# First product of each VectorE block moved to its masks, shorter norm and routing per FFN tile, 1600 columns per block in heads with FFN

## Chip, cores and metric

The kernel runs on one core of one Trainium2 chip. The metric is the device time of one execution in microseconds; lower is better. The core has five engines that run their own instruction queues in order and meet only through semaphores: TensorE (PE: matmuls; PEld is its weight load), VectorE (DVE), ScalarE (ACT), GpSimd (POOL) and SyncE (SP: it issues the DMAs here).

## What is computed

One layer on x of shape (4, 1024, 128) in fp32: an attention block and a mixture of experts, each with a residual and a LayerNorm.

```python
Q, K, V = proj(x, Wq, bq), proj(x, Wk, bk), proj(x, Wv, bv)        # (4, 16 heads, 1024, 8)
for w in range(16):                                                # "wavelengths"
    m = cos(phase_modulators)[w]                                   # one factor per head
    s = einsum('bhqd,bhkd->bhqk', Q * m, K * m) / sqrt(8)
    s = s * cos(KERR * s * s)
    acc += softmax(s, -1) @ V * interference_weights[w]
x = layernorm(x + (acc / 16) @ Wo + bo)
p = softmax(x @ router_w + router_b)                               # 9 entries: 8 experts and "keep x"
gates = the two largest of p, the others 0
y = sum_e gates[e] * (gelu(x @ w1[e]) @ w2[e]) + gates[8] * x
out = layernorm(x + y)
```

A flag that the device works out (largest |Q| times largest |K|) chooses the path in which `cos(KERR * s * s)` is 1; only that path runs here. All 16 wavelengths of a head then share one score matrix and differ by a factor inside the exponential.

## The kernel before

There are 64 heads in all (4 batches of 16). For each head the shifted scores lie in SBUF as `scores` (128 x 8192: 8 key tiles of 1024 queries), and 16 waves follow, one for each wavelength. ACT takes the exponential of the scores into one of two slots of `ring` (L700), and PE multiplies with V and sums in PSUM (`weigh_values`, L825). ACT may write a slot when PE has released it (`slot_free`), so it can be up to two waves ahead of PE.

In the eight odd waves of a head ACT leaves the last columns out, and VectorE makes them with an exponential of its own, one **block** per odd wave: `EARLY_COLS` = 1664 columns in the first 16 heads, `LATE_COLS` = 1536 in the other 48. A block has these steps. In `exponents`: the bits `score * scale + base` as an integer (L980 on DVE; for blocks 2, 3, 5 and 6 on POOL, L659), the mantissa masked into the unused end of ring slot 1 (`mant`, L983) and the power of two masked into `vpower` (L984). In `polynomials`: three products of two tensors each, `probs = (mant + gamma) * probs` (L989), `mant = (mant + alpha) * mant` (L990), `probs = (mant + beta) * probs` (L992). PE then adds the `vpower` part (L832) and the `vprobs` part (L840) of the wave. All matmuls of a wave are cut at 512 columns and lie in four column groups of the array.

The order of work on each engine is written out by hand, by slots `at` = 0 to 15, one for each wave. `vector_head` (DVE) has in slot `at`: the row maxima of the next head (`reduce_max`, L952, two each in slots 0 to 3), `set_row` (L956, slot 5), the copies of the next scores out of PSUM (`copy_scores`, L962, two each in slots 6 to 9), `copy_numer` (L1005) and `normalise` (L1012 to L1017) for finished sums, and last in each slot, from slot 1 on, `blocks_of`: `exponents` of block (at+3)/2 in odd slots, `polynomials` of the same block in the even slot behind it (in slot 0 it comes ahead of the row maxima). A block is so made about three waves before PE needs it. PE's queue (`head_products`) has after wave `at` the matching matmuls: `max_tile` (L752) for the row maxima, each of which needs a PSUM buffer that DVE has read, `broadcast_rowmax` (L760), which needs all eight maxima, and `shifted_tile` (L789).

The last 48 heads are run as 24 pairs, and each pair also does the feed-forward part of one tile of 128 tokens. Part 1 (first head of the pair): projection, LayerNorm (`layer_norm`, slot 10), router logits (slot 13, `tile_part_one_vector`), and in waves 12 to 15 the hidden layer (`tile_slice`, 16 instructions after each wave, L882, copied out by `copy_hidden`, L1050). Part 2: ACT takes the softmax's exponential and Gelu after its wave 3 (L730, L732, with two table loads), DVE the routing in slot 4 (`tile_gates`, which calls `route`), PE the second product after waves 10 to 13 (L894), and DVE sums (L1061) and normalises in slot 15 (`tile_finish`, again `layer_norm`). Each small DVE step of these is passed through `then`, which counts a semaphore up and waits for it before the next step; a pair has `TILE_STEPS` = 54 of them. The last eight tiles follow after the last head (lines from L1438 on), with `layer_norm` and `route` for four tiles at once.

## Time and profile before

| | |
|---|---|
| median of 3 runs | 6813.72 us (6811.94 to 6815.97) |
| profiled execution | 6811.23 us, of which span of the trace 6809.5 us |
| ACT busy | 6640.2 us (98%) |
| DVE busy | 6137.6 us (90%) |
| PE busy | 6034.4 us (89%), weight loads 2327.2 us |
| POOL busy | 508.7 us (7%) |

All numbers of the profile are of one execution. An instruction's time runs from its start to its end; on one engine the next one can start a little before that end (about 0.1 us), so that sums of busy times are a little too high and the distance between two starts is the better price. The end of a matmul is modelled. "Idle before" is the time an engine did nothing ahead of an instruction, with what ended it.

### The profile page before, as it was taken

The numbers are of one execution on the slowest core, as the hardware profiler recorded it, in microseconds if no ns is written. First come the engines' busy times: TensorE is split into PE (matmuls) and PEld (weight loads), VectorE is DVE, ScalarE is ACT, GpSimd is POOL, SyncE is SP. The second block draws the span as 40 slices with busy tenths as digits, with TensorE's granted clock in tenths as the row PEclk, the third lists the DMA queues.
The fourth block names the chain that finished last, engine by engine and source line by source line (L and its number), as shares of the span: only waits on it lengthen the run. The fifth ranks groups of instructions, "written<-read, shape, count | busy, mean of one in ns | idle before, by whom it ended". The sixth has DMA issues, their size and how long they took to land.

```text
span 6809.5 us, 124518 instructions
## 1 busy us (share of the span) xinstructions
PE 6034.4 (89%) x48580; PEld 2327.2 (34%) x48580; DVE 6137.6 (90%) x6716; ACT 6640.2 (98%) x1209; POOL 508.7 (7%) x480
## 2 busy tenths in 40 slices
PE   8888888888989889899898898989899898989988
PEld 3333332332333333333333333333333333333336
DVE  8999999998999999999999999999999999999983
ACT  6999999999999999999999999999999999999993
POOL 0000100000000000000000000000000000000000
PEclk8999999999999999999999999999999999999999
DMA  2000000000101001001010010000010100100000
GB/s 62 5 3 5 5 3 5 5 3 7 31 23 31 22 26 31 20 26 31 22 29 23 23 31 21 26 27 24 26 32 20 30 23 23 31 21 26 27 20 36
DMA packets 127704, 150.90 MB, mean 22 GB/s; under 512 B 76704, under 2 KB 96032, under 8 KB 126880
## 3 DMA queue, kind: packets, MB, share of 16 engines
q1 hardware_dynamic: 122976, 140.57, 7.2%
q8 instruction: 437, 7.16, 0.4%
q10 hardware_dynamic: 4160, 2.10, 0.1%
q14 instruction: 131, 1.07, 0.1%
HBM read 132.14 MB, written 10.49 MB: 21 GB/s over the span
## 4 chain that ended last, share of the span: by engine, by line
ACT 49%; PE 28%; issue 14%; ACTq 5%; DVE 3%; DMA 0%; SPq 0%; DVEq 0%
ACT ring L700 48%; PE pv L825 19%; ACTq L697 4%; PE sc L882 2%; PE tr L850 2%; PE pv L840 2%; PE sc L752 1%; PE tr L1448 1%; PE sc L1438 1%; ACT tile_h L732 1%; DVE ring L990 1%; ACTq L698 1%; ACT L732 0%; PE sc L789 0%; DVE vprobs L989 0%
## 5 line engine op out<-in xcount | busy, mean ns | idle before, releaser
L700 ACT ACTIVATE ring<-scores 128x6656 f32<-128x6656 f32 (+2 forms) x1023 | 6425.6, 6372 | 18.9 <-PE pv L825 12.7
L825 PE MATMUL pv<-ring,vh 128*32 128x512 f32 x29696 | 3940.3, 626 | 697.4 <-ACT ring L700 693.1
L825 PEld LDWEIGHTS pv<-ring,vh 128*32 128x32 f32 x29696 | 1003.1, 114 | 3212.0 <-issue 2036.0
L832 PE MATMUL pv<-vpower,vlast 128*32 128x512 f32 (+1 forms) x3328 | 966.4, 569 | 0.0
L992 DVE SCALAR_TENSOR_TENSOR vprobs<-ring,vprobs 128x1536 f32<-128x1536 f32 (+1 forms) x512 | 917.3, 1792 | 17.6
L989 DVE SCALAR_TENSOR_TENSOR vprobs<-ring,vprobs 128x1536 f32<-128x1536 f32 (+1 forms) x512 | 914.5, 1786 | 19.7 <-issue 10.3
L990 DVE SCALAR_TENSOR_TENSOR ring<-ring 128x1536 f32<-128x1536 f32 (+1 forms) x512 | 913.4, 1784 | 0.0
L659 POOL TENSOR_SCALAR vprobs<-scores,tile_small 128x1536 int32<-128x1536 f32 (+1 forms) x256 | 403.5, 1576 | 6061.8 <-DVE vprobs L992 3256.4
L952 DVE TENSOR_REDUCE rowmax<-sc 128x1 f32<-128x1024 f32 x512 | 601.5, 1217 | 58.4 <-PE sc L752 55.9
L962 DVE COPY scores<-sc 128x1024 f32<-128x1024 f32 (+1 forms) x504 | 591.5, 1215 | 8.7 <-PE sc L789 8.7
L840 PE MATMUL pv<-vprobs,vlast 128*32 128x512 f32 (+1 forms) x3328 | 533.4, 567 | 0.0
L983 DVE TENSOR_SCALAR ring<-vprobs 128x1536 int32<-128x1536 int32 (+1 forms) x512 | 497.8, 972 | 20.8 <-POOL vprobs L659 9.9
L984 DVE TENSOR_SCALAR vpower<-vprobs 128x1536 int32<-128x1536 int32 (+1 forms) x512 | 495.9, 968 | 0.0
L850 PEld LDWEIGHTS tr<-fold,numer 128*128 128x128 f32 x3072 | 371.8, 191 | 324.2 <-issue 321.4
L850 PE MATMUL tr<-fold,numer 128*128 128x64 f32 x3072 | 424.5, 281 | 1.9 <-DVE numer L1005 1.9
L1005 DVE COPY numer<-pv 128x512 f32<-128x512 f32 x384 | 263.2, 685 | 121.6 <-PE pv L840 86.7
L752 PE MATMUL sc<-kt_,qt 8*128 8x512 f32 x2048 | 335.7, 641 | 26.3 <-DVE rowmax L952 26.2
L789 PE MATMUL sc<-qt,kt_ 9*128 9x512 f32 x2016 | 292.9, 640 | 2.3 <-DVE qt L956 2.3
L980 DVE TENSOR_SCALAR vprobs<-scores,scales_log 128x1536 int32<-128x1536 f32 (+2 forms) x256 | 263.4, 1029 | 7.8 <-DVE tile_z L1032 6.9
L832 PEld LDWEIGHTS pv<-vpower,vlast 128*32 128x32 f32 x3328 | 256.9, 110 | 37.0 <-issue 21.4
L1012 DVE RECIPROCAL recip<-tr 128x48 f32<-128x48 f32 (+1 forms) x192 | 80.7, 420 | 191.5 <-PE tr L850 191.5
L840 PEld LDWEIGHTS pv<-vprobs,vlast 128*32 128x32 f32 x3328 | 133.7, 110 | 305.8 <-issue 303.8
(186 smaller groups left out, 2757.4 us busy)
## 6 DMA issues: line engine op xcount, KB each, us to landing
tile_w<-in_L_ffn_w SPq DMA_DIRECT2D x192, 512.0 KB, 3.8
qt<-q_scratch SPq DMA_DIRECT2D x256, 36.0 KB
kt_<-k_scratch SPq DMA_DIRECT2D x256, 36.0 KB
ring<-in_L_ffn_w SPq DMA_DIRECT2D x2, 2048.0 KB, 11.4
ring<-in_L_attn_x ACTq DMA_DIRECT2D x4, 512.0 KB, 8.0
q_scratch<-ring SPq DMA_DIRECT2D x4, 512.0 KB, 5.1
k_scratch<-ring SPq DMA_DIRECT2D x4, 512.0 KB, 5.6
v_scratch<-ring SPq DMA_DIRECT2D x4, 512.0 KB, 5.4
```

The source lines that it names most:

```text
L700: nc.scalar.activation(ring[:, i % SLOTS, 0:cols], scores[:, bass.ds(n % 2, 1), :, :].rearrange("p o k s -> p (o k s)")[:, 0:cols], ACT.Ex ...
L825: last = nc.tensor.matmul(sums(g, begin, min(end, edge)), vh[:, buf, kt, window], ring[:, w % SLOTS, begin:min(end, edge)], start=(first a ...
L832: nc.tensor.matmul(sums(g, begin, end), vlast[:, buf, kt - KT + VTILES, 0, window], vpower[:, at, begin - edge:end - edge], start=False, s ...
L840: last = nc.tensor.matmul(sums(2 * qh + kt % 2, begin, end), vlast[:, buf, kt - KT + VTILES, 1, window], vprobs[:, at, begin - edge:end - ...
L850: last = nc.tensor.matmul(tr[:, 0, at * 2 * VC:(at + 1) * 2 * VC], numer[:, blk * P:(blk + 1) * P], fold[:, :], start=True, stop=True)
L952: nc.vector.tensor_reduce(rowmax[:, t:t + 1], sc[:, t % 2, :], axis=AX.X, op=ALU.max).then_inc(sc_free, 1)
L962: nc.vector.tensor_copy(scores[:, bass.ds(m % 2, 1), k, :].rearrange("p o s -> p (o s)"), sc[:, use % 2, :]).then_inc(sc_free, 1)
L983: nc.vector.tensor_scalar(mant.bitcast(I32), bits, MANTISSA, ONE, ALU.bitwise_and, ALU.bitwise_or).then_inc(vexp_step, 1)
L984: nc.vector.tensor_scalar(vpower[:, at, 0:cols].bitcast(I32), bits, EXPONENT, None, ALU.bitwise_and).then_inc(vexp_step, 1)
L989: nc.vector.scalar_tensor_tensor(probs, mant, EXP2_GAMMA, probs, ALU.add, ALU.mult).then_inc(vexp_step, 1)
L990: nc.vector.scalar_tensor_tensor(mant, mant, EXP2_ALPHA, mant, ALU.add, ALU.mult).then_inc(vexp_step, 1)
L992: nc.vector.scalar_tensor_tensor(probs, mant, EXP2_BETA, probs, ALU.add, ALU.mult).then_inc(vexp_step, 1)
```

## The change

1. In each block the first product (`probs = (mant + gamma) * probs`) is issued at the end of `exponents`, in the slot of the masks, and no longer at the start of `polynomials`. It waits for the masks by the same semaphore count as before. This holds for all 64 heads.
2. `layer_norm` and `route` of the tiles in pairs become `tile_norm` and `tile_route`: a Newton step has two instructions in place of three, epsilon and the factor -0.5 are one instruction, choosing the largest entry has four instructions in place of five, and the subtraction of the largest logit moves into the bias of ACT's exponential. 54 counted steps of a pair become 45. The last eight tiles keep the old functions.
3. `LATE_COLS` goes from 1536 to 1600: in each of the 384 blocks of the 48 later heads ACT makes 64 columns fewer and DVE 64 more. 1536 is three times 512, and 1600 is not a multiple: one main matmul then has 448 columns, and the `vpower` and the `vprobs` part have each one more matmul, of 64 columns.

```diff
+HALF_SEED = RSQRT_SEED - 2.0 ** 30 - 2.0 ** 22
...
-EARLY_COLS, LATE_COLS = 1664, 1536
+EARLY_COLS, LATE_COLS = 1664, 1600
...
+        def tile_norm(then, src, dst, dve):
+            stats, mv, half_, y_, t_ = t_norm
+            then(nc.vector.bn_stats(stats[:, 0, :], src))
+            apart(dve)
+            then(nc.vector.bn_aggr(mv[:, 0, :], stats[:, 0, :]))
+            then(nc.vector.tensor_scalar(half_, mv[:, :, 1], EPS, -0.5, ALU.add, ALU.mult))
+            then(nc.vector.tensor_scalar(y_.bitcast(I32), half_.bitcast(I32), -0.5, HALF_SEED, ALU.mult, ALU.add))
+            for _ in range(3):
+                then(nc.vector.scalar_tensor_tensor(t_, y_, y_, half_, ALU.mult, ALU.mult))
+                then(nc.vector.scalar_tensor_tensor(y_, t_, 1.5, y_, ALU.add, ALU.mult))
+            return nc.vector.tensor_scalar(dst, src, mv[:, 0, 0:1], y_, ALU.subtract, ALU.mult)
+
+        def tile_route(then):
+            lg, ex, pr, eq, oh, oh2, gates = (a[:, 0, :] for a in t_route)
+            m4, s4, r4 = t_four
+
+            def pick(dst, src):
+
+                then(nc.vector.tensor_reduce(m4, src, axis=AX.X, op=ALU.max))
+                then(nc.vector.scalar_tensor_tensor(eq, src, m4, rank[:, :], ALU.is_equal, ALU.mult))
+                then(nc.vector.tensor_reduce(m4, eq, axis=AX.X, op=ALU.max))
+                then(nc.vector.tensor_scalar(dst, eq, m4, None, ALU.is_equal))
+
+            then(nc.vector.tensor_reduce(s4, ex, axis=AX.X, op=ALU.add))
+            then(nc.vector.reciprocal(r4, s4))
+            then(nc.vector.tensor_scalar(pr, ex, r4, None, ALU.mult))
+            pick(oh, pr)
+            then(nc.vector.scalar_tensor_tensor(lg, oh, -2.0, pr, ALU.mult, ALU.add))
+            pick(oh2, lg)
+            then(nc.vector.tensor_tensor(oh, oh, oh2, ALU.add))
+            then(nc.vector.tensor_tensor(gates, oh, pr, ALU.mult))
...
-                nc.scalar.activation(t_ex, t_lg, ACT.Exp).then_inc(tile_exp, 1)
+                nc.scalar.activation(t_ex[:, 0, :], t_lg[:, 0, :], ACT.Exp, bias=t_four[0]).then_inc(tile_exp, 1)
...
             nc.vector.tensor_scalar(vpower[:, at, 0:cols].bitcast(I32), bits, EXPONENT, None, ALU.bitwise_and).then_inc(vexp_step, 1)
+            probs = vprobs[:, at, 0:cols]
+            dve.wait_ge(vexp_step, base + STEPS_OF[block] - 3)
+            nc.vector.scalar_tensor_tensor(probs, mant, EXP2_GAMMA, probs, ALU.add, ALU.mult).then_inc(vexp_step, 1)
 
         def polynomials(dve, m, block, cols):
             base, probs, mant = share(m, block), vprobs[:, block % VBUFS, 0:cols], ring[:, 1, KT * S - cols:KT * S]
-            dve.wait_ge(vexp_step, base + STEPS_OF[block] - 3)
-            nc.vector.scalar_tensor_tensor(probs, mant, EXP2_GAMMA, probs, ALU.add, ALU.mult).then_inc(vexp_step, 1)
+            dve.wait_ge(vexp_step, base + STEPS_OF[block] - 2)
...
-                layer_norm(then, tile_z[:, :], tile_x1[:, :], 1, t_norm, dve).then_inc(tile_x1_made, 1)
+                tile_norm(then, tile_z[:, :], tile_x1[:, :], dve).then_inc(tile_x1_made, 1)
...
-                then(nc.vector.tensor_reduce(t_four[0], t_lg, axis=AX.X, op=ALU.max))
-                nc.vector.tensor_tensor(t_lg, t_lg, wide(t_four[0], 1), ALU.subtract).then_inc(tile_logits_made, 1)
+                nc.vector.tensor_reduce(t_four[0], t_lg, axis=AX.X, op=ALU.max, negate=True).then_inc(tile_logits_made, 1)
...
-            route(then, t_route, t_four, 1)
+            tile_route(then)
...
-            layer_norm(then, tile_z[:, :], tile_out[:, :], 1, t_norm, dve).then_inc(tile_done, 1)
+            tile_norm(then, tile_z[:, :], tile_out[:, :], dve).then_inc(tile_done, 1)
...
-        TILE_STEPS = 54
+        TILE_STEPS = 45
```

## Rows read from the trace of the kernel before

**Rows 1.** The page, part 1: busy us, share of the span, instructions.

```profile
PE 6034.4 (89%) x48580; PEld 2327.2 (34%) x48580; DVE 6137.6 (90%) x6716; ACT 6640.2 (98%) x1209; POOL 508.7 (7%) x480
```

**Rows 2.** Windows: stretch, length, busy PE, PEld, DVE, ACT, POOL, clock, DMA, GB/s.

```profile
2830.88:3039.59 208.71, 187.28 (x1494) 71.11 (x1490) 190.55 (x219) 207.92 (x37) 15.06 (x14) 0.95 0.09 25
3039.59:3247.27 207.68, 188.77 (x1534) 71.99 (x1530) 192.20 (x220) 207.57 (x37) 15.06 (x14) 0.97 0.09 26
1790.67:6578.68 4788.01, 4320.04 (x34726) 1643.62 (x34718) 4399.09 (x5013) 4778.19 (x830) 347.10 (x322) 0.96 0.09 26
```

**Rows 3.** Waits of ACT, whole span: us in total, times, longest us.

```profile
ACT ring L700 <- PE pv L825: 12.7, 14, 8.0
ACT ring L700 <- PE pv L840: 4.1, 19, 0.3
```

**Rows 4.** Groups by line and shape, ACT: count, busy us, mean ns, idle before.

```profile
L700 ACT ACTIVATE ring<-scores 128x6656 f32<-128x6656 f32 x384 | 2206.2, 5745 | 4.5 <-PE pv L840 4.1
L700 ACT ACTIVATE ring<-scores 128x6528 f32 x120 | 676.5, 5637 | 0.0
```

**Rows 5.** Timeline of ACT in two late pairs: start, us, instruction, count, idle before.

```profile
2850.30 157.84 ACT L700 ACTIVATE ring<-scores 128x8192 f32<-128x8192 f32 x25 [0.30 <-PE pv L825]
3008.29 12.82 ACT L700 ACTIVATE ring<-scores 128x6656 f32<-128x6656 f32 x2 [0.15 <-PE pv L840]
3021.37 18.32 ACT L700 ACTIVATE ring<-scores 128x6656 f32<-128x6656 f32 x3 [0.26 <-PE pv L840]
...
3046.03 201.35 ACT L700 ACTIVATE ring<-scores 128x8192 f32<-128x8192 f32 x32
```

**Rows 6.** Groups by line and shape, DVE: a product and a mask at both widths.

```profile
L992 DVE SCALAR_TENSOR_TENSOR vprobs<-ring,vprobs 128x1536 f32<-128x1536 f32 x384 | 675.1, 1758 | 13.2
...
L983 DVE TENSOR_SCALAR ring<-vprobs 128x1536 int32<-128x1536 int32 x384 | 366.9, 956 | 18.6 <-POOL vprobs L659 9.9 <-issue 2.1
...
L992 DVE SCALAR_TENSOR_TENSOR vprobs<-ring,vprobs 128x1664 f32<-128x1664 f32 x128 | 242.2, 1892 | 4.4
...
L983 DVE TENSOR_SCALAR ring<-vprobs 128x1664 int32<-128x1664 int32 x128 | 130.9, 1022 | 2.2
```

**Rows 7.** Timeline of DVE, two steps of the routing one behind the other.

```profile
3061.36 0.17 DVE L509 TENSOR_TENSOR tile_small<-tile_small 128x9 f32<-128x9 f32 x1
3061.56 0.17 DVE L510 TENSOR_TENSOR tile_small<-tile_small,rank 128x9 f32<-128x9 f32 x1
```

**Rows 8.** Timeline of DVE, the three products of one block in slot 4.

```profile
2951.52 1.76 DVE L989 SCALAR_TENSOR_TENSOR vprobs<-ring,vprobs 128x1536 f32<-128x1536 f32 x1
2953.20 1.75 DVE L990 SCALAR_TENSOR_TENSOR ring<-ring 128x1536 f32<-128x1536 f32 x1
2954.98 1.76 DVE L992 SCALAR_TENSOR_TENSOR vprobs<-ring,vprobs 128x1536 f32<-128x1536 f32 x1
```

**Rows 9.** Waits of DVE in two late pairs (2830.88 to 3247.27): total us, times, longest.

```profile
DVE recip L1012 <- PE tr L850: 11.0, 7, 3.5
```

**Rows 10.** Timeline of PE, a whole even wave twice; then the window around the first.

```profile
2995.62 5.24 PE L825 MATMUL pv<-ring,vh 128*32 128x512 f32 x32 [2.17 <-ACT ring L700]
...
3010.29 3.64 PE L825 MATMUL pv<-ring,vh 128*32 128x512 f32 x32
...
2995.00:3001.00 6.00, 5.38 (x34) 1.37 (x34) 5.38 (x7) 6.00 (x2) 0.00 (x0) 0.72 0.00 1
```

**Rows 11.** Timeline of PEld: odd wave's first load and the load behind it, early, late.

```profile
1016.07 0.16 PEld L825 LDWEIGHTS pv<-ring,vh 128*32 128x32 f32 x8 [0.76 <-ACT ring L700]
...
1020.52 0.31 PEld L789 LDWEIGHTS sc<-qt,kt_ 9*128 9x128 f32 x8 [0.84 <-issue]
...
3016.74 0.16 PEld L825 LDWEIGHTS pv<-ring,vh 128*32 128x32 f32 x8
...
3021.17 0.52 PEld L882 LDWEIGHTS sc<-tile_x1T,tile_w 128*128 128x128 f32 x4 [0.84 <-issue]
```

**Rows 12.** Timeline of PE: the broadcast of the row maxima in part 1.

```profile
2949.80 2.05 PE L760 MATMUL sc<-ident,rowmax 128*128 128x128 f32 x16 [0.81 <-DVE rowmax L952]
```

## The prediction, made before the changed kernel was run

> **What bounds the kernel now.** I read the busy shares of the page first, then windows cut at ACT's router exponential, which gives one row for each late pair of heads, then ACT's waits, and last the timelines of ACT, PE and DVE in two pairs that follow each other. ACT is busy 98% of the span, DVE 90%, PE 89% [rows 1]. The windows say it more sharply: in a late pair of 207.68 us ACT is busy 207.57 us, DVE 192.20 and PE 188.77; the pair before it takes 208.71 us with ACT busy 207.92 [rows 2]. So ACT sets the pace nearly alone, and what a change is worth is the time it takes from ACT, as long as neither PE (which releases the ring slots) nor DVE (which makes the columns ACT leaves out) comes late. ACT waits for PE 14 and 19 times, 16.8 us in all; the longest, 8.0 us, is in the first head, which the change leaves at its width [rows 3]. The other 32 come to 8.8 us, and they don't lie evenly: one pair has waits of 0.30, 0.15 and 0.26 us, the next has 32 waves in a row without any [rows 5]. With the overlap that a wait also breaks (about 0.1 us each) such a pair costs 208.71 - 207.68 = 1.03 us more. Over the 23 periods of the long window the waits cost 4788.01 - 23 x 207.68 = 11.4 us [rows 2]. That is all ACT could win beyond shorter work of its own.
>
> Why only some pairs wait shows on PE. A whole even wave is 32 instructions in 3.64 us at the higher clock level (2.4 GHz), but 5.24 us for the one that starts at 2995.62, behind 2.17 us without work; the granted clock around it is 0.72, a mean of full and half (1.2 GHz) [rows 10]. It loses 1.6 us just ahead of waves 12 to 15 of part 1, where PE has the hidden layer as well and can't catch up: ACT's next waits (0.15, 0.26) are there [rows 5].
>
> **1600 columns, ACT's side.** The two shapes of the short activation give the price of a column: (5745 - 5637) / (6656 - 6528) = 0.844 ns [rows 4]. 48 heads x 8 blocks x 64 columns = 24,576 columns, **20.7 us** less on ACT. All of it lies on the path.
>
> **1600 columns, DVE's side.** A product costs (1892 - 1758) / 128 = 1.05 ns a column and a mask (1022 - 956) / 128 = 0.52 ns [rows 6]; the bits (on DVE in half of the blocks) I price like a mask. Per block 64 x (3 x 1.05 + 2 x 0.52 + 0.5 x 0.52) = 0.285 us, per pair (16 blocks) 4.6 us.
>
> **The moved product.** It issues no DMA, passes no queue of SP or POOL, and is as long as before. What changes is its neighbours. Independent neighbours start 2953.20 - 2951.52 = 1.68 us apart, a dependent one 2954.98 - 2953.20 = 1.78 [rows 8]: a direct wait for one's own last result costs 0.10 us. Now the product always stands right behind the mask that it waits for, and where no other work separates the slots the second product stands right behind it: between 0 and 2 x 0.10 us per block, I take one, 1.6 us per pair. The Trainium skill, "VectorE: DVE Perf Modes", section "The DRAIN you can't avoid", says that a semaphore between chained Vector operations costs nothing extra, since the flush happens anyway. By that rule the term would be 0; the pitch in the trace says otherwise, and the final time is the same by either, as the term lies under ACT. On the other side the product moves ahead of places where DVE stands idle: `normalise` in slots 6 and 12 waits for PE's transposes, 11.0 us in two pairs, up to 3.5 us at once [rows 9]. There the product fills time that was lost, and the block is finished up to 1.8 us sooner behind it. What it delays is the row maxima of slot 2 and the copies of slots 6 and 8, each by up to 1.8 us. Those of slots 3, 7 and 9 see as many products ahead of them as before.
>
> **Shorter norm and routing.** Steps start 0.20 us apart [rows 7]. Nine fewer are 1.8 us per pair of DVE, hidden under ACT; steps with a per-partition operand in place of a broadcast I price the same (from 0.15 to 0.25 us each changes nothing). ACT's exponential gets a bias and no extra instruction: 0 to 0.1 us per pair, I take 0. The sum on DVE is +4.6 + 1.6 - 1.8 = **+4.4 us per pair**, against 207.68 - 192.20 = 15.5 us that it is not busy [rows 2]. If that cover were gone, each microsecond over it would cost 24 us in all.
>
> **1600 columns, PE's side.** The uneven cut has a twin in the early heads: 1664 is also cut inside a 512 piece, with the same number of matmuls. From the first weight load of an odd wave to the load behind the wave it takes 1020.52 - 1016.07 = 4.45 us there, against 3021.17 - 3016.74 = 4.43 us for 1536 [rows 11]: **+0.02 us** a block. The small piece now has 64 columns and not 128 and follows one of 448; I bound that by 0 and 0.1 us and take 0.02. PE idles in most waves, where this is hidden. It isn't in waves 12 to 15. There ACT went from 3008.29 to 3021.37 with two waves of 12.82 us and a wait of 0.26 [rows 5], so PE dictates 13.08 us. ACT's two waves shrink by 0.05 and PE's grow by 0.02, so in pairs that wait there the wait grows by 0.07 for each two waves, with the upper bound of the cut by 0.15. Over the two or three places of a pair that is 0.2 to 0.4 us, and about half of the 24 pairs have it: **3 us** back (2 to 10, if more pairs fall in).
>
> **Early heads, start, tail.** There only the moved product applies. Ahead of its short waves there ACT is idle for 0.0 us [rows 4], and DVE has only the direct waits more than now: 0, at most 2 us for the later `set_row` of slot 5. Start and tail keep their code: 0.
>
> **Sum.** -20.7 + 3 = -17.7 us on the span of 6809.5. The profiled execution was 6811.23 us, the median 6813.72; the same difference on the median gives **6796 us**.
>
> **The rivals.**
> - *The clock decides otherwise, against.* Which wave pays half clock depends on where PE's idle spots fall, and the pair gets about 0.9 us shorter, so the pattern of every other pair won't stay. If every pair had its waits (1.03 us, and 0.3 more by the cut and the shorter waves), that is 24 x 1.33 = 32 us in place of 11.4: the gain is 20.7 - 20.5, **6813 to 6814 us**. For it: PE still idles 2.17 us ahead of wave 12, and ACT outruns PE a little more. Against: one of two pairs passes with none today, and nothing makes PE's gaps longer.
> - *The clock decides otherwise, for.* If the new rhythm keeps the slow waves away from waves 4 and 12, up to 11.4 us of waits go as well: 20.7 + 11.4 = 32, or halfway 26: **6782 to 6788 us**.
>  The Trainium skill, "TensorE: Matmul & The Clock Gate", section "What's actually happening", says that how many slow matmuls one and the same kernel has depends on the phase at which they fall. The rows agree in that neighbouring pairs of equal code differ; by that rule both of these rivals are open.
> - *DVE comes late: slower.* PE's broadcast in slot 4 needs all eight row maxima and already waits 0.81 us for the last [rows 12]. PE then starts wave 5 late. An odd wave takes PE 4.45 us [rows 11] against ACT's 12.82 - 5.75 = 7.07 for the even wave beside it [rows 4, 5], so about 2.6 - 0.8 = 1.8 us may be lost before ACT feels it. That is the point. If the moved product (1.8 us) and the columns of three blocks (0.85) all arrived at the last maxima, 2.65 - 1.8 = 0.85 us would be lost in each of 48 heads, 41 us: 6796 + 41 = **6837 us**. Against it: between the first and the last row maxima there are three products as before (one in slot 1, two in slot 2, where there were three in slot 2), and only one block's columns and a wait are added, 0.4 to 0.5 us.
> - *The change doesn't do what it says* has no room: the columns are a constant, and ACT's shape follows from it.
>
> **How the numbers follow.** Forecast, 15 to 24 us gained: 0.50. For (over 24): 0.14. Gain of 5 to 15, half of the first rival or a PE cut at its upper bound: 0.20. All of the first rival (within 5 of nothing): 0.09. Slower: 0.07, nearly all of it by over 0.2%. The range reaches from 6785 to 6809, and leaves out about 2 in 10. What a measurement of this kernel can tell from no change is about 0.2%, 13.6 us, so "faster" begins below 6800.1. Faster: 0.14 + 0.50 + a bit of the next case, 0.66. Same: 0.28. Slower by over 0.2%: 0.06.
>
> **What would show it.** ACT's short activation should be near 5691 ns x384, and the mean late pair near 207.4 us, where it is 208.17 now (208.1 if the first rival holds in full). ACT's waits in late pairs: 6 to 12 us in all; 25 or more is the first rival. DVE busy in a late pair: about 196 us, with the idle time before L1012 cut by half or more. PE's broadcast may wait up to 1.3 us for the row maxima; over 2.5 us in every head, and ACT waiting in waves 6 and 7 of both heads, is the slower case. An odd late wave on PE near 4.45 us; if 4.55, the cut was priced too low.

## The result, and the profile after

| | before | after |
|---|---|---|
| median | 6813.72 us | **6828.0 us** (15 runs, 6826.84 to 6829.69) |
| profiled execution, its span | 6811.23 us, 6809.5 us | 6828.3 us, 6826.6 us |

The changed kernel is slower: the ratio is 1.0022, with a 95% interval of 1.0015 to 1.003. The prediction was 6796 us, and its range ended at 6809.

The page after, part 1 (busy us, share, instructions), answers to [rows 1]. ACT is busy 11 us less and DVE 126 us more, and yet the span grew by 17.1 us.

```profile
PE 6078.7 (89%) x50116; PEld 2427.4 (36%) x50116; DVE 6263.4 (92%) x6500; ACT 6629.1 (97%) x1209; POOL 559.6 (8%) x480
```

Groups of ACT by line and shape (count, busy us, mean ns, idle before), to be laid beside [rows 4]:

```profile
L733 ACT ACTIVATE ring<-scores 128x6592 f32<-128x6592 f32 x384 | 2184.5, 5689 | 13.7 <-PE pv L873 13.7
...
L733 ACT ACTIVATE ring<-scores 128x6528 f32 x120 | 676.4, 5636 | 15.1 <-PE pv L873 15.1
```

The short activation was forecast at 5691 ns and took 5689, so 384 x 0.056 = 21.5 us of ACT's work did go (5745 - 5689 = 56 ns each). The second row holds the surprise: the early heads, whose activation keeps its width and where ACT had been idle for 0.0 us, now idle 15.1. ACT's timeline (start, us, instruction, count, idle before) shows that they are four waits, of 3.7 to 3.8 us, three heads (303.6 us) apart:

```profile
427.81 299.77 ACT L733 ACTIVATE ring<-scores 128x6528 f32 x48 [3.69 <-PE pv L873]
731.38 299.82 ACT L733 ACTIVATE ring<-scores 128x6528 f32 x48 [3.80 <-PE pv L873]
1034.98 299.83 ACT L733 ACTIVATE ring<-scores 128x6528 f32 x48 [3.78 <-PE pv L873]
1338.60 362.30 ACT L733 ACTIVATE ring<-scores 128x6528 f32 x58 [3.79 <-PE pv L873]
```

The timelines of DVE (first three lines) and of PE ahead of the first of them:

```profile
414.69 1.02 DVE L1017 TENSOR_SCALAR vpower<-vprobs 128x1664 int32<-128x1664 int32 x1
415.74 1.89 DVE L1020 SCALAR_TENSOR_TENSOR vprobs<-ring,vprobs 128x1664 f32<-128x1664 f32 x1
417.55 1.28 DVE L989 SCALAR_TENSOR_TENSOR qt<-sc,row_sign,qt 128x1024 f32<-128x1024 f32 x1
...
418.88 2.09 PE L822 MATMUL sc<-qt,kt_ 9*128 9x512 f32 x8 [2.49 <-DVE qt L989]
420.90 4.49 PE L858 MATMUL pv<-ring,vh 128*32 128x512 f32 x19
```

The same place in the kernel before, PE's timeline:

```profile
415.99 1.14 PE L789 MATMUL sc<-qt,kt_ 9*128 9x512 f32 x8 [0.29 <-DVE qt L956]
417.06 2.37 PE L825 MATMUL pv<-ring,vh 128*32 128x512 f32 x19
```

In heads without an FFN tile `set_row` (L989 here) is the last instruction of slot 5, behind the step of the block, so the moved product (L1020) now stands ahead of it. PE's `shifted_tile` needs what `set_row` writes, and so waits 2.49 us where it waited 0.29: 2.2 us more, one product (1.8) and the direct waits of two blocks on DVE. Behind that gap the matmuls run at the lower level (1.2 GHz): the shifted tile takes 2.09 us for 1.14 and the first 19 matmuls of the odd wave 4.49 for 2.37; the granted clock is 0.50 over the window 418.88 to 425.30. ACT then waits 3.69 us for that wave. Over the stretch 200 to 1600 PE waits here 14 times, 18.0 us in all (before: 7 times, 2.0 us), but ten of the waits are 0.65 to 1.05 us, and the tiles behind them take 1.14 us, as at the higher level. The next head, PE's timeline:

```profile
520.81 1.14 PE L822 MATMUL sc<-qt,kt_ 9*128 9x512 f32 x8 [0.66 <-DVE qt L989]
521.88 2.37 PE L858 MATMUL pv<-ring,vh 128*32 128x512 f32 x19
```

Why every third head? In the head of the 2.49 us DVE is already late. A whole wave before the row maxima is slow (it is so in the kernel before too, at 373.54, where DVE also waits 3.17 us), `max_tile` comes late by it, and DVE waits for that. PE, then DVE:

```profile
374.24 5.34 PE L858 MATMUL pv<-ring,vh 128*32 128x512 f32 x32 [2.41 <-ACT ring L733]
...
387.24 1.23 DVE L985 TENSOR_REDUCE rowmax<-sc 128x1 f32<-128x1024 f32 x1 [3.17 <-PE sc L785]
```

In the next head the wave at this place takes 3.64 us (at 477.88). The moved product comes on top of that delay. This reading rests on these two heads; no run took the slow wave away. The loss is all in this part of the kernel: ACT's first router exponential of a pair begins at 1807.54 us, against 1790.67 before, 16.9 us later.

Now the late pairs, the windows of [rows 2] cut at the same place (stretch, length, busy PE, PEld, DVE, ACT, POOL, clock, DMA, GB/s):

```profile
2848.37:3056.56 208.19, 189.64 (x1582) 75.79 (x1578) 196.12 (x210) 207.24 (x38) 17.24 (x14) 0.96 0.08 25
3056.56:3264.80 208.24, 189.65 (x1582) 75.77 (x1578) 196.10 (x210) 207.29 (x37) 17.25 (x14) 0.96 0.08 25
1807.54:6596.28 4788.74, 4358.03 (x36206) 1742.48 (x36198) 4509.66 (x4808) 4767.07 (x829) 396.59 (x322) 0.96 0.08 26
```

The 23 periods take 4788.74 us, against 4788.01: the 21.5 us taken from ACT bring nothing. DVE's load came as forecast: 4509.66 / 23 = 196.1 us a pair, against 4399.09 / 23 = 191.3. ACT's timeline in one pair, to be laid beside [rows 5]:

```profile
2867.77 157.29 ACT L733 ACTIVATE ring<-scores 128x8192 f32<-128x8192 f32 x25 [0.25 <-PE pv L858]
3025.34 12.82 ACT L733 ACTIVATE ring<-scores 128x6592 f32<-128x6592 f32 x2 [0.29 <-PE pv L873]
3038.45 18.21 ACT L733 ACTIVATE ring<-scores 128x6592 f32<-128x6592 f32 x3 [0.28 <-PE pv L873]
...
3075.98 157.32 ACT L733 ACTIVATE ring<-scores 128x8192 f32<-128x8192 f32 x25 [0.25 <-PE pv L858]
3233.58 12.82 ACT L733 ACTIVATE ring<-scores 128x6592 f32<-128x6592 f32 x2 [0.29 <-PE pv L873]
```

Before, every other pair was free of waits; now each has the same three (the first pair two), and they stand behind two whole even waves of PE that run mostly at the lower level, wave 12 of part 1 and wave 4 of part 2 (PE's timeline; granted clock 0.68 and 0.64 over the two; at the higher level such a wave takes 3.64 us, [rows 10]):

```profile
3012.55 5.34 PE L858 MATMUL pv<-ring,vh 128*32 128x512 f32 x32 [1.51 <-ACT ring L733]
...
3070.18 5.65 PE L858 MATMUL pv<-ring,vh 128*32 128x512 f32 x32 [3.81 <-ACT ring L733]
```

The gap of 3.81 us falls behind the time in which ACT does its router exponential, Gelu and two table loads (3056.56 to 3063.10) and sends no wave; PE has run through its queue and stands.

### The profile page after: what moved, and what is told of

It reads as the page before. It is cut to its first block, busy times and chain, and to the rows that moved or that the text cites. A ratio compares the mean times of both kernels' runs of the same rounds, so it can differ in the third digit from the quotient of the medians.

```text
span 6826.6 us, 127647 instructions
## 1 busy us (share of the span) xinstructions
PE 6078.7 (89%) x50116; PEld 2427.4 (36%) x50116; DVE 6263.4 (92%) x6500; ACT 6629.1 (97%) x1209; POOL 559.6 (8%) x480
## 4 chain that ended last, share of the span: by engine, by line
ACT 38%; PE 27%; issue 17%; DVE 14%; ACTq 4%; DVEq 1%; POOL 0%; DMA 0%; SPq 0%; POOLq 0%
ACT ring L733 36%; PE pv L858 17%; ACTq L730 3%; DVE rowmax L985 3%; PE sc L915 3%; DVE scores L995 2%; DVE ring L1025 2%; DVE vpower L1017 1%; PE tr L883 1%; PE pv L873 1%; PE sc L785 1%; DVE vprobs L1020 1%; DVE ring L1016 1%; PE sc L1472 1%; PE tr L1482 1%
## 5 line engine op out<-in xcount | busy, mean ns | idle before, releaser
L733 ACT ACTIVATE ring<-scores 128x6592 f32<-128x6592 f32 (+2 forms) x1023 | 6412.3, 6350 | 46.4 <-PE pv L873 28.8
L858 PE MATMUL pv<-ring,vh 128*32 128x512 f32 (+1 forms) x29696 | 3958.7, 626 | 628.0 <-ACT ring L733 623.8
L865 PE MATMUL pv<-vpower,vlast 128*32 128x512 f32 (+2 forms) x4096 | 978.9, 507 | 0.0
L1020 DVE SCALAR_TENSOR_TENSOR vprobs<-ring,vprobs 128x1600 f32<-128x1600 f32 (+1 forms) x512 | 943.3, 1842 | 17.7
L1027 DVE SCALAR_TENSOR_TENSOR vprobs<-ring,vprobs 128x1600 f32<-128x1600 f32 (+1 forms) x512 | 943.1, 1842 | 17.6
L1025 DVE SCALAR_TENSOR_TENSOR ring<-ring 128x1600 f32<-128x1600 f32 (+1 forms) x512 | 940.2, 1836 | 15.3 <-issue 5.9
L692 POOL TENSOR_SCALAR vprobs<-scores,tile_small 128x1600 int32<-128x1600 f32 (+1 forms) x256 | 413.9, 1617 | 6027.7 <-DVE vprobs L1027 3111.8
L873 PE MATMUL pv<-vprobs,vlast 128*32 128x512 f32 (+2 forms) x4096 | 545.4, 502 | 0.0
L1016 DVE TENSOR_SCALAR ring<-vprobs 128x1600 int32<-128x1600 int32 (+1 forms) x512 | 510.6, 997 | 21.2 <-POOL vprobs L692 12.4
L1017 DVE TENSOR_SCALAR vpower<-vprobs 128x1600 int32<-128x1600 int32 (+1 forms) x512 | 508.6, 993 | 0.0
L1013 DVE TENSOR_SCALAR vprobs<-scores,scales_log 128x1600 int32<-128x1600 f32 (+2 forms) x256 | 269.9, 1054 | 7.8 <-DVE tile_z L1067 6.9
```

The source lines that it names most:

```text
L733: nc.scalar.activation(ring[:, i % SLOTS, 0:cols], scores[:, bass.ds(n % 2, 1), :, :].rearrange("p o k s -> p (o k s)")[:, 0:cols], ACT.Ex ...
L858: last = nc.tensor.matmul(sums(g, begin, min(end, edge)), vh[:, buf, kt, window], ring[:, w % SLOTS, begin:min(end, edge)], start=(first a ...
L865: nc.tensor.matmul(sums(g, begin, end), vlast[:, buf, kt - KT + VTILES, 0, window], vpower[:, at, begin - edge:end - edge], start=False, s ...
L873: last = nc.tensor.matmul(sums(2 * qh + kt % 2, begin, end), vlast[:, buf, kt - KT + VTILES, 1, window], vprobs[:, at, begin - edge:end - ...
L1016: nc.vector.tensor_scalar(mant.bitcast(I32), bits, MANTISSA, ONE, ALU.bitwise_and, ALU.bitwise_or).then_inc(vexp_step, 1)
L1017: nc.vector.tensor_scalar(vpower[:, at, 0:cols].bitcast(I32), bits, EXPONENT, None, ALU.bitwise_and).then_inc(vexp_step, 1)
```

## The experiments

Each time is a median of 5 to 11 runs, each ratio is to the kernel before, with its 95% interval. The "small" and "streaming" matmuls below are extra work whose sums nothing reads.

### The product back where it was, in the early heads alone

```diff
-            dve.wait_ge(vexp_step, base + STEPS_OF[block] - 3)
-            nc.vector.scalar_tensor_tensor(probs, mant, EXP2_GAMMA, probs, ALU.add, ALU.mult).then_inc(vexp_step, 1)
+            if cols == LATE_COLS:
+                dve.wait_ge(vexp_step, base + STEPS_OF[block] - 3)
+                nc.vector.scalar_tensor_tensor(probs, mant, EXP2_GAMMA, probs, ALU.add, ALU.mult).then_inc(vexp_step, 1)
...
+            if not (cols == LATE_COLS):
+                dve.wait_ge(vexp_step, base + STEPS_OF[block] - 3)
+                nc.vector.scalar_tensor_tensor(probs, mant, EXP2_GAMMA, probs, ALU.add, ALU.mult).then_inc(vexp_step, 1)
```

> The changed kernel, but in the first 16 heads (1664 columns) the first product is back at the start of the three products; the later heads keep all of the change. Theory (the whole loss is the late set_row of the early heads, and in the later heads what ACT saves is given back to waits for PE): about 6828 - 15 = 6813 us, with no wait of ACT of 3.7 us in the early heads and the later pairs still at 208.2 us. Rival (the later heads lose through VectorE's load, the early ones are only a part): over 6818 us. If the late set_row is not the cause at all: 6828 us.

Measured: 6811.59 us (6809.69 to 6813.77), ratio 0.9998 (0.9989 to 1.0007). This is 16.4 us less than the whole change, and ACT's waits in the early heads are one of 0.2 us. The late pairs still take 208.2 us.

### The kernel before, with the product moved in the early heads alone

```diff
+            probs = vprobs[:, at, 0:cols]
+            if cols == EARLY_COLS:
+                dve.wait_ge(vexp_step, base + STEPS_OF[block] - 3)
+                nc.vector.scalar_tensor_tensor(probs, mant, EXP2_GAMMA, probs, ALU.add, ALU.mult).then_inc(vexp_step, 1)
...
-            dve.wait_ge(vexp_step, base + STEPS_OF[block] - 3)
-            nc.vector.scalar_tensor_tensor(probs, mant, EXP2_GAMMA, probs, ALU.add, ALU.mult).then_inc(vexp_step, 1)
+            if not (cols == EARLY_COLS):
+                dve.wait_ge(vexp_step, base + STEPS_OF[block] - 3)
+                nc.vector.scalar_tensor_tensor(probs, mant, EXP2_GAMMA, probs, ALU.add, ALU.mult).then_inc(vexp_step, 1)
+            dve.wait_ge(vexp_step, base + STEPS_OF[block] - 2)
```

> The kernel before, with the product moved in the first 16 heads alone. Theory: the four waits of 3.7 us come back, 6813.7 + 15 = 6828 us or a little more, though not one other part of the change is in it. Rival (the early waits need something else of the change): 6814 us.

Measured: 6830.72 us, ratio 1.0028 (1.0017 to 1.0039). ACT's waits in the stretch 200 to 1600:

```profile
ACT ring L700 <- PE pv L840: 15.0, 4, 3.8
```

Four waits of 3.65 to 3.81 us as in the whole change (three, four and three heads apart here), and 17 us. Doing this one part alone costs what undoing it gives back.

### `set_row` ahead of the moved product

The whole change, but DVE does `set_row` at the start of slot 5 of the early heads and the exponents behind it.

```diff
-                    elif at == 5 and part:
+                    elif at == 5:
                         set_row(dve, n + 1)
...
-                if more and at == 5 and not part:
-                    set_row(dve, n + 1)
```

> The whole change, with set_row ahead of the masks and the moved product in the early heads, as the later heads have it. Theory (the late set_row is what costs 15 us): 6812 us, like the kernel with the product put back, and PE waits for qt in the early heads no more than before (2 us in all, now 18). Rival (any order that has the product in slot 5 of the early heads is late): 6825 us or more.

Measured: 6812.22 us, ratio 0.9999 (0.999 to 1.0008). PE's timeline at the place where it waited 2.49 us:

```profile
416.47 1.14 PE L822 MATMUL sc<-qt,kt_ 9*128 9x512 f32 x8
417.55 2.37 PE L858 MATMUL pv<-ring,vh 128*32 128x512 f32 x19
```

The product is still moved and as long as it was; only what stands behind it changed, and 15.8 us came back. So the cost isn't the product but the place of `set_row`. The late pairs are as in the whole change, with three waits each.

### 1600 columns alone

```diff
-EARLY_COLS, LATE_COLS = 1664, 1536
+EARLY_COLS, LATE_COLS = 1664, 1600
```

> The kernel before with 1600 columns in the later heads and nothing else. If ACT alone set the pace: 6813.7 - 20.7 = 6793 us. Theory (a later pair stays near 208.2 us as long as PE's slow stretches fall on the same waves): 6811 to 6816 us, with the waits of ACT for PE grown from 16.8 to about 35 us. Rival (VectorE, with 4.6 us more per pair and none of the relief, comes late): 6825 us or more, with PE waiting for row maxima far more than before.

Measured: 6820.51 us (6810.64 to 6827.07), ratio 1.0007 (0.9998 to 1.0016). The runs fall into two groups, five at 6811 to 6813 us and six at 6820 to 6827, so a loss isn't shown by the interval, but neither is any of the 20.7 us. In the profiled execution (6820.51) 20 of the 23 late pairs take 207.9 to 208.6 us and three take 211.4. The waits of ACT in the late heads, and of PE for the row maxima:

```profile
ACT ring L700 <- PE pv L825: 23.7, 12, 4.2
ACT ring L700 <- PE pv L840: 7.7, 29, 0.3
...
PE sc L752 <- DVE rowmax L952: 43.7, 44, 3.1
```

In the kernel before the last one is 18.5 us, none over 0.8. The runs with streaming below show such a wait in front of a slow wave.

### The shorter norm and routing alone

`LATE_COLS` at 1536 and the product in `polynomials`; the rest of the change stays.

```diff
-EARLY_COLS, LATE_COLS = 1664, 1600
+EARLY_COLS, LATE_COLS = 1664, 1536
...
-            probs = vprobs[:, at, 0:cols]
+
+        def polynomials(dve, m, block, cols):
+            base, probs, mant = share(m, block), vprobs[:, block % VBUFS, 0:cols], ring[:, 1, KT * S - cols:KT * S]
             dve.wait_ge(vexp_step, base + STEPS_OF[block] - 3)
             nc.vector.scalar_tensor_tensor(probs, mant, EXP2_GAMMA, probs, ALU.add, ALU.mult).then_inc(vexp_step, 1)
-
-        def polynomials(dve, m, block, cols):
...
-            dve.wait_ge(vexp_step, base + STEPS_OF[block] - 2)
```

> The kernel before with the shorter norm and routing alone. All of it lies under ACT: 6813.7 us within 3 on either side by the forecast's term of nothing. If small shifts of VectorE's work move PE's slow stretches onto other waves, up to 8 us either way.

Measured: 6812.91 us, ratio 1.0001 (0.9992 to 1.001): nothing. But here too the late pairs take 208.2 us (208.2 to 208.7), with one wait of about 0.5 us each, where the kernel before had two kinds of pairs.

### Small matmuls to keep PE from standing

To the kernel with `set_row` first, 12 small matmuls ahead of wave 4 of part 2 and 5 ahead of wave 12 of part 1.

```diff
+        def keep_busy(pe, count):
+            for _ in range(count):
+                nc.tensor.matmul(pv[:, 0, 0:64], ident[:, :], ident[:, 0:64], start=True, stop=True)
```

> The one before it, and PE is given work that nobody reads in its two idle spots ahead of the waves without slack: 12 small matmuls behind wave 3 of part 2, 5 behind wave 11 of part 1. Theory (the later pairs lose ACT's gain because those waves run at half clock): the clock stays at its higher level there, ACT's waits of 0.25 and 0.29 us in each pair go, a pair falls from 208.2 to about 206.9 us, 24 x 1.3 = 31 us: 6812 - 31 = 6781 us. Rival (it is VectorE's load that holds the pair at 208.2): no change, 6812 us, or slower by the extra work.

Measured: 6811.64 us, ratio 0.9999 (0.9989 to 1.0008). The waits behind wave 12 are gone, but wave 4 is as slow as ever (PE's timeline):

```profile
3461.34 4.07 PE L933 MATMUL pv<-ident 128*128 128x64 f32 x24
3467.57 6.34 PE L858 MATMUL pv<-ring,vh 128*32 128x512 f32 x32 [2.16 <-ACT ring L733]
```

PE had 4.07 us of its gap filled, at a granted clock of 0.69, and the wave still took 6.34 us, at 0.57. ACT's one wait there grew to 0.95 us. The late pairs spread from 207.0 to 210.0 us, with a mean of 208.16 as before. The same matmuls in the kernel before:

> The kernel before with the same idle spots of PE filled and nothing of the change. Theory: the waits of every other pair go, at most 11 us: 6803 us, a pair 207.7 us. Rival: 6813 us.

Measured: 6812.52 us, ratio 0.9999 (0.999 to 1.0008); nothing either. With the five ahead of wave 12 kept and the twelve left out:

> As the filled kernel, but only the spot ahead of wave 12 of part 1 is filled. Theory: the two waits of 0.29 us behind wave 12 go (about 0.8 us a pair with what a wait breaks of the overlap), the wait behind wave 4 of part 2 stays and may grow up to 1 us, since its slow stretch is free to shift: 6790 to 6806 us.

Measured: 6800.93 us, ratio 0.9983 (0.9974 to 0.9992). One kind of wait is gone, and it shows in the time: the twelve small matmuls had cost 6811.64 - 6800.93 = 10.7 us. The wait behind wave 4 is 0.9 to 1.2 us now, and the mean pair 207.85 us.

### Streaming matmuls in the long gap

In place of the twelve small ones, six sets of four matmuls of 512 columns in the four column groups, as in a wave; the five ahead of wave 12 stay.

```diff
+        def keep_streaming(pe, sets, buf):
+            for _ in range(sets):
+                for g in range(G):
+                    nc.tensor.matmul(pv[g * VC:(g + 1) * VC, 0, :], vh[:, buf, 0, VAT:VAT + VC], scores[:, buf, 0, 0:HALF], start=True, stop=True)
...
+                        if at == 3 and part == 2 and tile_no is not None:
+                            keep_streaming(pe, 6, buf)
```

> The filled kernel (set_row first, 5 small matmuls ahead of wave 12), but the idle spot ahead of wave 4 of part 2 is filled with 24 matmuls of 512 columns in the four column groups, like those of a wave, about 5.1 us, in place of the 12 small ones. Theory (the pair is held at 208.2 us by one slow wave 4): wave 4 runs in 3.6 us and not in 5.3 to 6.3, ACT's wait of 0.25 to 1.2 us behind it goes, a pair falls to about 206.9 us: 6781 us. Rival (VectorE's load holds the pair): the slow wave goes, but the pair stays at 208.2 us, 6812 us.

Measured: **6789.46 us** (6787.94 to 6792.66), ratio 0.9965 (0.9952 to 0.9979), the fastest kernel of the study. PE's timeline, then ACT's in one pair:

```profile
3666.66 5.36 PE L934 MATMUL pv<-scores,vh 128*32 128x512 f32 x48
3671.83 3.62 PE L858 MATMUL pv<-ring,vh 128*32 128x512 f32 x32
...
3657.62 0.29 ACT L763 ACTIVATE tile_small<-tile_small 128x9 f32<-128x9 f32 x1
...
3664.16 200.39 ACT L733 ACTIVATE ring<-scores 128x8192 f32<-128x8192 f32 x32
3864.45 0.29 ACT L763 ACTIVATE tile_small<-tile_small 128x9 f32<-128x9 f32 x1
```

Wave 4 is at the higher level (granted clock 1.00 over the extra matmuls and over the wave), ACT runs 32 waves without a wait, and the pair takes 3864.45 - 3657.62 = 206.83 us. That is close to the undisturbed pair of before less the columns, 207.68 - 16 x 0.056 = 206.78 us [rows 2]. So DVE's load, 196 us, doesn't hold the pair at 208.2. Other pairs of this run still have a wait, of up to 1.1 us, 9.3 us in 15 waits in all.

### Which part earns it, once PE is held at work

Five more kernels carry the same streaming and small matmuls. First the kernel before with them:

> The kernel before with the same two spots filled. Theory: a pair falls from 208.17 to 207.7 us, 11 us at most: 6802 us. With the kernel above this gives what the 64 columns are worth once PE keeps its clock: 20 us between the two. Rival: 6813 us and no difference between the two.

Measured: 6814.33 us, ratio 1.0003 (0.9994 to 1.0012). It gained nothing. Most pairs take 207.5 us, but six waits of up to 2.8 us, 14.2 us in all, bring that back. PE's timeline ahead of one:

```profile
3763.78 3.21 PE L752 MATMUL sc<-kt_,qt 8*128 8x512 f32 x8 [1.46 <-DVE rowmax L964]
3766.91 5.93 PE L825 MATMUL pv<-ring,vh 128*32 128x512 f32 x32
```

PE waits 1.46 us for the row maxima, and the granted clock is 0.66 over the tile behind that and 0.61 over the whole wave. The 3.21 us of the tile are not all clock: its second half waits for DVE again (PEld stands for 0.83 us between its two groups of four loads), and where the same place came at a granted clock of 1.00 it took 2.26 us (at 1991.49 in the kernel with 1536 columns below). In slot 0 DVE makes three products before its first row maxima; with the first product moved it makes two. Two kernels were added to test this and the columns, one at a time. First 1600 columns with the same extra matmuls, the product not moved, old norm:

> The kernel before with 1600 columns and the same streaming and small matmuls (their sums are never read), the first product left in the polynomials, old norm and routing. With the product moved the same kernel took 6791.4 us. If the move matters in the late heads, by letting the row maxima of slot 0 pass one product sooner, PE's max_tile waits here about 1.5 to 3 us for them, falls to the lower clock, and the whole even wave behind it takes about 5.9 us: several ACT waits of 2 to 4 us as in the two runs that keep the product (1536 with streaming: 6 waits, 14.2 us; 1600 without: 13 waits, 24.0 us), 6805 to 6820 us. If the move matters only in the early heads, where the new order of set_row already takes its cost away, 6790 to 6793 us.

Measured: 6814.49 us (6809.0 to 6816.2), ratio 1.0002 (0.9993 to 1.0011). Around 4180, DVE and then PE (timelines):

```profile
4174.30 1.83 DVE L1001 SCALAR_TENSOR_TENSOR vprobs<-ring,vprobs 128x1600 f32<-128x1600 f32 x1 [0.48 <-issue]
4176.05 1.82 DVE L1002 SCALAR_TENSOR_TENSOR ring<-ring 128x1600 f32<-128x1600 f32 x1
4177.90 1.82 DVE L1004 SCALAR_TENSOR_TENSOR vprobs<-ring,vprobs 128x1600 f32<-128x1600 f32 x1
4179.64 2.35 DVE L964 TENSOR_REDUCE rowmax<-sc 128x1 f32<-128x1024 f32 x2
...
4180.91 3.21 PE L752 MATMUL sc<-kt_,qt 8*128 8x512 f32 x8 [2.93 <-DVE rowmax L964]
4184.05 5.12 PE L825 MATMUL pv<-ring,vh 128*32 128x512 f32 x32
```

The granted clock is 0.50 over the tile and 0.71 over the wave. ACT's longest wait of the run, 3.48 us, follows at 4189. In all it waits 30.5 us in the late heads, 20 times. The same kernel with the product moved (and `set_row` first):

> The streaming kernel with the norm and routing of before (54 steps), so VectorE has 1.8 us more to do in each pair. Theory (ACT sets the pace, VectorE has cover left): the same time as with the short ones, 6781 us within 3. Rival (VectorE is close to the bound): up to 24 x 1.8 = 43 us more, 6790 to 6824 us.

Measured: 6791.39 us, ratio 0.9969 (0.9957 to 0.9982). The move is worth 6814.49 - 6791.39 = **23 us** here (22 by the two ratios). PE waits for row maxima at most 1.3 us, and ACT for PE 7.7 us in all. The early heads have hardly a part in it: ACT's first router exponential begins at 1789.61 us, against 1790.69 with the product not moved, while the mean late pair takes 207.14 us against 208.15. The new norm and routing are the rest of the way to 6789.46, which the intervals don't tell from nothing. Then the columns: the fastest kernel at 1536.

> The kernel of the run with set_row first and streaming matmuls (6789.5 us), with LATE_COLS back at 1536; the streaming and small matmuls write sums that are never read. If ACT's columns lie on the path once PE's clock is held up, 384 blocks x 0.056 us = 21.5 us come back: 6811 us, an undisturbed late pair of 206.83 + 0.9 = 207.7 us, ACT's waits as they were (9 us). If the gain of that run was all clock and the columns are worth nothing, 6790 us and pairs still at 206.8.

Measured: 6803.41 us (6799.86 to 6805.45), ratio 0.9987 (0.9978 to 0.9996). ACT's only wait in the late heads, and its waves in one pair:

```profile
ACT ring L733 <- PE pv L858: 0.4, 1, 0.4
...
3042.39 201.16 ACT L733 ACTIVATE ring<-scores 128x8192 f32<-128x8192 f32 x32
```

A pair takes 207.6 us, so the columns are on the path: 201.16 - 200.39 = 0.77 us a pair. Of the 21.5 us, 6803.41 - 6789.46 = 14 arrive; the rest comes back with the 9.3 us of waits, against 0.4 here. Laid side by side, the kernels with the extra matmuls show that the columns pay only with the product moved: without the move 1536 and 1600 columns take 6814.33 and 6814.49 us, with it (and the new norm) 6803.41 and 6789.46. Last, 1664 columns in all heads:

> The streaming kernel with 1664 columns in all heads. If ACT sets the pace there too: another 20.7 us less, 6760 us. VectorE gets 4.6 us more per pair and is then busy in 201 of 206 us, so I expect it to come late in places: 6765 to 6800 us. If it is the bound: over 6800 us.

Measured: 6823.06 us, ratio 1.0014 (1.0005 to 1.0023), slower than all that was expected. Of the 23 pairs 14 take 208.1 to 208.3 us again, the others more, up to 211.1. PE's waits in the late heads:

```profile
PE tr L900 <- DVE tile_x L512: 45.9, 22, 3.0
```

DVE makes the tile's normalised row too late for PE's transpose, 3.0 us at most, where it is 0.6 at 1600. In the one pair followed, wave 12 comes behind such a wait of 2.06 us and the five small matmuls and takes 5.34 us (at 3205.96), and ACT then waits 0.97, 0.29 and 0.29 us. So DVE's cover seems to end between the two; no run tested this apart.

## Why the prediction was wrong

**The step that failed** is the term for the early heads: "0, at most 2 us for the later `set_row` of slot 5". The place was named, and priced by DVE's delay alone. It was not followed to PE, which stands for it: 14 waits of up to 2.5 us. Nor to what PE does behind such a wait: in every third head the tile and the first part of the odd wave ran at the lower level, in the head shown 0.95 and 2.1 us longer, and ACT waited 3.7. Measured: 15 us of waits, and 16 to 17 us by undoing the part, by doing it alone, or by moving `set_row` ahead. That ACT was idle for 0.0 us there was read as cover. It was true of the kernel before only.

**The second step** is "All of it lies on the path" for ACT's 20.7 us, with only "3 us back" for PE (2 to 10). The work did go (21.5 us), and the late pairs gave all of it back. That is the first rival, "the clock decides otherwise, against", which had a chance of 0.09: its price was 1.03 + 0.3 = 1.33 us in every pair. Measured, 208.21 - 206.83 = 1.38. Of its signs the pair came (208.1 us or so), but ACT's waits in the late pairs are 18.5 us and not "25 or more": three waits of 0.82 us together cost 1.38, so a wait breaks more of the overlap than the 0.1 us that the prediction took, about 0.19. With PE's clock held up the term holds as priced for an undisturbed pair, and 14 of 21.5 us reach the time. Between the forecast of -17.7 on the span and the +17.1 measured lie 34.8 us: 16.9 from the early heads, 18.4 in the late pairs (17.7 that didn't come and 0.7 more), and -0.5 in the tail.

**What held.** ACT's short activation: 5691 ns forecast, 5689 measured. DVE in a late pair: about 196 forecast, 196.12; its busy time rose by 4.8 us a pair, where 4.4 was forecast for work and waits together. PE's broadcast: up to 1.3 us forecast for its wait, 1.3 measured. The moved product fills DVE's idle time ahead of `normalise`: 11.0 us in two pairs [rows 9], 3.0 now. An odd late wave on PE: from 3033.79 to 3038.25, 4.46 us, near the 4.45 forecast.

**Mis-sized, without effect.** Of the shorter norm and routing: its steps with a second per-partition operand are dearer than the steps that they replace, 220 ns (L510) and 228 to 232 ns (L521, L523, L527) against about 160 and 170 for those without. The term of -1.8 us a pair was too large, but the part was worth nothing measurable either alone or with streaming. ACT's exponential with its bias takes 0.29 us for 0.20, the upper bound given.

**The other rival.** "DVE comes late: slower" named the row maxima of slot 4. In the whole change PE waited for them up to the 1.3 us forecast, and none of ACT's waits stands behind them. But the mechanism is real in slot 0 and in the opposite variant: with 1600 columns and the product *not* moved, the maxima of slot 0 come late, PE's wave behind them is slow, and the streaming pair of runs differs by 23 us. That all of the 23 us comes by this way is read from the waits (30.5 against 7.7 us) and not tested apart. The prediction called the row maxima of slot 2 delayed by the move and did not see that those of slot 0 come a product sooner, nor what that would be worth.

**The direct wait.** DVE's timeline in a late head (a mask, then the three products):

```profile
2968.20 0.98 DVE L1017 TENSOR_SCALAR vpower<-vprobs 128x1600 int32<-128x1600 int32 x1
2969.22 1.83 DVE L1020 SCALAR_TENSOR_TENSOR vprobs<-ring,vprobs 128x1600 f32<-128x1600 f32 x1
2971.08 1.82 DVE L1025 SCALAR_TENSOR_TENSOR ring<-ring 128x1600 f32<-128x1600 f32 x1
2972.94 1.82 DVE L1027 SCALAR_TENSOR_TENSOR vprobs<-ring,vprobs 128x1600 f32<-128x1600 f32 x1
```

The first two products are 1.86 us apart with the wait between them, where the same two, with no wait, were 1.75 in the kernel with the product not moved (4174.30 to 4176.05 above). So the 0.1 us for a direct wait is there, as [rows 8] had it, and lies under ACT. The Trainium skill, "VectorE: DVE Perf Modes", section "The DRAIN you can't avoid", puts the extra cost of such a semaphore at nothing; here the measured 0.11 us decides.

**Which waves are slow.** Late pairs of equal code were of two kinds in one execution before (207.68 and 208.71 us, [rows 2]), and of one kind after a change as small as the norm's. The Trainium skill, "TensorE: Matmul & The Clock Gate", section "What's actually happening", says that the number of slow matmuls of one and the same kernel depends on the phase at which they fall. The two kinds of pairs agree with this; that phase is the reason, no run here shows.

**What stays open.** At least 20 of the 23 late pairs took 208.1 to 208.3 us in the whole change and in five other kernels (product back early, `set_row` first, product moved early, norm alone, small matmuls in the kernel before), though the last three have 1536 columns and so 0.9 us more of ACT's work in a pair; the waits fill the rest each time. Why the sum comes out the same was not found. Nor was the move tried alone in the late heads, without the columns and the norm. Nor was it tried to place `set_row` in another slot, or the row maxima of slot 0 ahead of all products.

## What to carry to other kernels

When work is moved within an in-order queue, list each instruction that it is now ahead of and follow its consumer, even where the bounding engine is idle for 0.0 us: a gap of 2.5 us on PE cost 3.7 on ACT here, as the matmuls behind it ran at half speed. When PE idles near the end of each stage, shorter work on the bounding engine can be paid back whole in slow waves; look for whole waves at the lower clock first, and try streaming work in the gap before the waves that matter. And price the parts in the company that they'll have: the columns alone were worth nothing that could be told, and with streaming but without the move nothing either; with streaming and the other part in place, the columns were worth 14 us and the move 23.

## What the runs showed of the hardware, unexpected

- Small matmuls did not hold the clock and streaming ones did, in the same gap: 24 records in 4.07 us (granted clock 0.69) ahead of a wave of 6.34 us (0.57), against 48 records in 5.36 us (1.00) ahead of one of 3.62 us (1.00). In the first PE also stood for 2.16 us behind them, so the runs don't tell the kind of matmul from the rest of the gap.
- Five small matmuls (1.23 us) ahead of wave 12 went with a fast wave at 1600 columns: it took 3.64 us behind them and a gap of 1.07 us (at 3821.47 in the fastest kernel), and the waits after it went. At 1664 columns, behind a wait of 2.06 us, the same five did not prevent a wave of 5.34 us.
- A gap of 1.46 us was followed by a granted clock of 0.66 over an 8-instruction tile and 0.61 over the whole wave behind it (5.93 us), but one of 0.52 us at the same place by 1.00 over both (wave 3.64 us). The tile took 3.21 and 2.26 us, both with a second wait for DVE inside.
